# Two graph layers that hand their tiles to the expert layers inside SBUF, and one exponential where there were two

### Which function is being tuned?

```python
x = x + L0_gnn(layernorm(x))      # layers of 12, 12 and 1 heads, 20000 edges
x = x + L0_ffn(layernorm(x))      # 8 experts, top 2, silu, 768-256-768
x = x + L1_gnn(layernorm(x))      # layers of 4 heads x 512 and 1 head, self loops added
x = x + L1_ffn(layernorm(x))      # 8 experts, top 2, relu, 768-384-768, biases
# one attention layer, per head:
z = x @ W
e = leaky_relu(el[src] + er[dst], 0.2)          # el, er: dot products of z with two vectors
alpha = exp(e - max over dst) / sum over dst
out = segment_sum(alpha * z[src], dst)          # + z in L0, + bias
```

### What was edited?

Three things change together.

1. In a one-head layer (`g2`, `g4`) a finished target tile is not stored. `finish` writes it, with the residual already added, into `acc`. The residual `x` is loaded one tile at a time on SP (`load_residual`, from the moment that the row maxima are done), and DVE adds the bias to it beforehand, and `z` where the layer adds it (`ready_nodes`). DVE normalises a tile as soon as it is finished (`norm_nodes`), and PE transposes and routes it between the sums (`turn_nodes`, `route_nodes`, placed by `NODES_AT`). Only the last tile is left to `moe_tensor`. The constants of the expert layer are loaded there too.
2. `g3` doesn't load `x2`. Its `prep` adds the gathered expert outputs to `acc` (`add_outputs`), and normalises from there. So the projection runs while the later tiles are still gathered. SP loads the score vectors and part 1 of the weights ahead of the last expert's stores of `y_rows`. The store of heads 1 to 3 goes from POOL's queue to ACT's; ACT waits for two or four stored tiles before it first writes a staging buffer. There are three pairs of gather buffers (`YG`) and not four, in both expert layers.
3. In the wide layers DVE first takes the larger linear branch (`lean`: `max(rb0 + 0.8 el, rb1)`), ACT makes one exponential of it with bias `0.2 el`, and DVE multiplies by the counts.

`add_loops` (self loops for `g3` and `g4`) moves behind the routing of `m0`, and the load of `b2` behind `placed`.

```diff
+        NODES_AT = {3: [0], 4: [1], 5: [2, 3], 6: [4, 5], 7: [6], 8: [7], 9: [8]}
+        def load_residual(e, L, M):
+            e.wait_ge(L.r_ready, L.since["r_ready"] + 1)
+            e.dma_start(M.wr, M.router.rearrange("(k p) e -> p k e", p=128)).then_inc(M.c_in, 16)
...
+            with e.Fori(0, HT) as i:
+                for u in range(2):
+                    t = 2 * i + u
+                    e.wait_ge(L.out_done, L.since["out_done"] + t + 1)
+                    e.dma_start(M.rawt[u], by_tile(M.res)[:, t, :]).then_inc(M.x_in[u], 16)
...
             if L.H == 1:
+                load_residual(e, L, L.moe)
                 return
...
-            for u in range(2):
-                store_outputs(EX - 2 + u)
+            store_outputs(EX - 2)
+            if following is not None:
+                load_vectors(e, following)
+                e.wait_ge(M.w_free, EX - 1)
+                apart(e)
+                load_projection(e, following, 1)
+            store_outputs(EX - 1)
             if following is not None:
                 n = all_tiles(e, M)
                 e.wait_ge(M.w_free, EX)
...
-                if t >= 4:
-                    e.wait_ge(M.y_done, t - 3)
+                if t >= YG:
+                    e.wait_ge(M.y_done, t - YG + 1)
...
                         ins.then_inc(L.ag_ready, 1)
                         if j == 1 and not last:
                             turn_r(h + 1, 1 - u)
+                        if L.H == 1:
+                            for t in NODES_AT.get(j, []):
+                                turn_nodes(e, L.moe, t)
...
+        def turn_nodes(e, M, t):
+            if t == 0:
+                e.wait_ge(M.c_in, 128 if M.bias else 112)
+            e.wait_ge(M.prepped, t + 1)
+            for g in range(2):
+                e.wait_ge(M.xt_ready, 2 * t + g + 2)
+                for k in range(4 * g, min(CK, 4 * g + 4)):
+                    ins = e.transpose(banks[g][:, (k % 4) * P:(k % 4 + 1) * P],
+                                      M.xn[t % 2][:, k * 128:(k + 1) * 128], ident[0:P, 0:P])
+                ins.then_inc(M.tp_ready, 1)
+            if t > 0:
+                route_nodes(e, M, t - 1)
...
+                    if L.spill and c == 1 and isinstance(i, int) and i == 0:
+                        held = 2 * (u + 1)
+                        e.wait_ge(moes[0].stored, 16 * held)
+                        e.wait_ge(L.prepped, L.since["prepped"] + held)
...
-                    e.activation(L.e[j % 2][0], L.rb[u][:, 0, cols], ACT.Exp, bias=L.elr[:, s, bass.ds(h, 1)])
-                    e.activation(L.e[j % 2][1], L.rb[u][:, 1, cols], ACT.Exp, bias=L.el2[:, s, bass.ds(h, 1)]).then_inc(L.e_ready, 1)
+                    e.activation(L.e[j % 2], L.m[j % 2], ACT.Exp, bias=L.el2[:, s, bass.ds(h, 1)]).then_inc(L.e_ready, 1)
...
             def prep(t, u, i):
+                if L.spill:
+                    x = moes[0].acc[:, t, :]
+                    add_outputs(e, st, moes[0], t)
+                    e.wait_ge(moes[0].y_done, t + 1)
+                    norm_a(e, st, x, u, L.half_prep)
+                    e.wait_ge(L.x_free, L.since["x_free"] + t + 1)
+                    norm_b(e, st, L.xin[u], x, u, L.mid, L.since["mid"] + t + 1, L.prepped)
+                    return
...
+            def ready_nodes(j):
+                M, u = L.moe, j % 2
+                x = M.rawt[u]
+                if j == 0:
+                    e.wait_ge(M.c_in, 128 if M.bias else 112)
+                e.wait_ge(M.x_in[u], 16 * (j // 2 + 1))
+                st.add(e.tensor_tensor(x, x, M.rbias, ALU.add))
+                st.wait()
+                if L.add_z:
+                    st.add(e.tensor_tensor(x, x, L.z[:, j, 0:C], ALU.add))
+                    st.wait()
+            def norm_nodes(j):
+                M, u = L.moe, j % 2
+                x = M.acc[:, j, :]
+                e.wait_ge(L.out_done, L.since["out_done"] + 2 + j + 1)
+                norm_a(e, st, x, u, M.half_prep)
+                if 1 < j + 1 < T:
+                    ready_nodes(j + 1)
+                e.wait_ge(M.xt_ready, 2 * j + 1)
+                e.wait_ge(M.xn_out[u], 16 * (j // 2 + 1))
+                norm_b(e, st, M.xn[u], x, u, M.mid, j + 1, M.prepped)
...
             if L.H == 1:
+                ready_nodes(0)
                 head(0, 0, True, True, 0)
-                finish(0, 1)
+                for j in range(T):
+                    if j >= 2:
+                        finish(0, j // HT, [j % HT])
+                    norm_nodes(j)
                 return
```

More of the change, by code:

```diff
@@ L264, in graph_transformer @@
         z_heads = dram("z_heads", (4, N, 512))
[L265 removed]
+        raw = [dram(f"raw{i}", (N, C)) for i in range(2)] + [None, dram("raw3", (N, 2048)), None]
         x2 = dram("x2", (N, C))
@@ L390, in graph_transformer @@
                 held = (L.H - 1) * L.D
-                L.stage = [carve(S_AT + 4 * N + u * held, P, held).rearrange("p (h f) -> p h f", h=L.H - 1) for u in range(2)]
+                L.stage = [carve(ACC_AT + u * held, P, held).rearrange("p (h f) -> p h f", h=L.H - 1) for u in range(2)]
             else:
@@ new lines, in graph_transformer @@
+            at += CK * EX
+            M.steps = carve(at, P, LIST)
+            at += LIST
+            M.order = carve(at, P, EX)
+            M.run = carve(at + EX, P, EX)
+            at += 2 * EX
+            M.node = carve(at, P, 2 * T)
+            at += 2 * T
+            M.b1 = carve(at, 128, EX * M.IC).rearrange("p (e c) -> p e c", e=EX)
+            at = KEPT_AT
+            M.slot_i = carve(at, P, 2 * T).bitcast(I32)
+            M.gate = [carve(at + (2 + k) * T, P, T) for k in range(2)]
@@ L678, in moe_sync @@
                 load_projection(e, following, 0)
-            with e.Fori(0, T) as t:
+            for t in range(4):
                 e.wait_ge(M.y_done, t + 1)
                 e.dma_start(by_tile(M.dst)[:, t, :], M.acc[:, t, :]).then_inc(M.stored, 16)
-            if following is not None:
-                load_projection(e, following, 1)
+                if t % 2:
+                    e.wait_ge(M.stored, 16 * (t + 1))
+            with e.Fori(4, T) as t:
+                e.wait_ge(M.y_done, t + 1)
+                e.dma_start(by_tile(M.dst)[:, t, :], M.acc[:, t, :]).then_inc(M.stored, 16)
             e.wait_ge(M.stored, 16 * T)
@@ L718, in _ @@
             p_is_free(e, layers[4])
-            moe_sync(e, moes[1], layers[4], None)
+            moe_sync(e, moes[1], None)
         def gat_gpsimd(e, L):
-            if L.spill:
-                with e.Fori(0, HT) as i:
-                    for u in range(2):
-                        t = 2 * i + u
-                        e.wait_ge(L.z_ready, L.since["z_ready"] + RING + len(L.chunks) * (t + 1))
-                        e.dma_start(z_heads[1:L.H, :, :].rearrange("h (t p) f -> p t h f", p=P)[:, t, :, :],
-                                    L.stage[u]).then_inc(L.spilled[u], 16)
             def store(h):
@@ L795, in _ @@
             for M in moes:
-                e.sem_inc(M.raw_free, 2)
+                e.sem_inc(M.xt_ready, 3)
+                for u in range(2):
+                    e.sem_inc(M.xn_out[u], 16)
                 e.sem_inc(M.y_sb, 1)
@@ L1194, in keep @@
                     ins.then_inc(L.z_ready, 1)
+                if L.spill:
+                    e.wait_ge(L.z_ready, L.since["z_ready"] + RING + NC * (t + 1))
+                    e.dma_start(z_heads[1:L.H, :, :].rearrange("h (t p) f -> p t h f", p=P)[:, t, :, :],
+                                L.stage[u]).then_inc(L.spilled[u], 16)
             mid(0, 0)
@@ L1733, in head @@
                         finish(before, half, FINISH_AT[j % T])
+                        if L.H == 1 and j % T == 3:
+                            ready_nodes(1)
             if L.batched:
```

370 lines of the change are left out of this document (172 added, 198 removed).

### What does the profiler show before the change?

How to read it: one execution, slowest core, us unless ns; L and a number is a source line. 1 busy time by engine, 2 the same in 40 slices (tenths; PEclk the granted TensorE clock), 3 DMA queues, 4 the chain that set the end, 5 groups by cost and what they waited for, 6 DMA issues and landing times.

```text
span 3694.4 us, 46491 instructions
## 1 busy us (share of the span) xinstructions
PE 2956.7 (80%) x14613; PEld 2181.0 (59%) x14614; DVE 1927.8 (52%) x3671; ACT 1221.7 (33%) x1947; POOL 235.1 (6%) x267
## 2 busy tenths in 40 slices
PE   6875899996589999679459529979995998935995
PEld 4542788883268888445347414448884554525773
DVE  6744999973589997262341123476641335133013
ACT  1111688871167777131013201133320223001110
POOL 0000000000000000000001200000000000000112
PEclk9887899998789999889659859979997999956996
DMA  1011112112111121201225631122213110123535
GB/s 62 0 39 53 45 51 66 54 32 70 46 48 57 60 60 30 70 14 30 90 101 181 196 140 50 51 71 76 79 40 115 45 45 5 30 107 105 181 115 171
DMA packets 98430, 266.18 MB, mean 72 GB/s; under 512 B 23909, under 2 KB 36655, under 8 KB 95437
## 3 DMA queue, kind: packets, MB, share of 16 engines
q1 hardware_dynamic: 64661, 186.03, 13.8%
q0 software_dynamic: 31056, 71.02, 7.4%
q10 hardware_dynamic: 2600, 7.68, 0.5%
HBM read 196.80 MB, written 70.30 MB: 72 GB/s over the span
## 4 chain that ended last, share of the span: by engine, by line
PE 38%; DMA 10%; DVE 4%; issue 2%; ACT 1%; SPq 1%; POOL 1%; ACTq 0%; POOLq 0%; DVEq 0%
PE psum L968 16%; PE psum L887 11%; DMA arena<-raw 5%; PE psum L1087 4%; PE psum L1096 4%; DMA arena<-y_rows,arena 2%; DMA arena<-x 1%; DMA arena<-xn_rows,arena 1%; DVE arena L1631 1%; PE psum L877 1%; POOL arena L777 1%; PE psum L1069 1%; PE psum L1074 0%; DVE arena L1633 0%; ACT arena L1366 0%
## 5 line engine op out<-in xcount | busy, mean ns | idle before, releaser
L887 PE MATMUL psum<-arena 128*125 128x384 f32 (+1 forms) x1840 | 664.7, 521 | 0.0
L968 PE MATMUL psum<-arena 125*125 125x256 f32 (+3 forms) x2400 | 626.5, 421 | 26.3 <-DVE arena L1633 26.2
L995 PEld LDWEIGHTS psum<-arena 125*125 125x125 f32 x4800 | 584.0, 192 | 69.2 <-DVE arena L1628 15.0
L995 PE MATMUL psum<-arena 125*125 (+1 forms) x4800 | 571.4, 272 | 13.3 <-DVE arena L1628 13.3
L968 PEld LDWEIGHTS psum<-arena 125*125 125x125 f32 x2400 | 449.7, 189 | 197.9 <-DVE arena L1633 41.9
L887 PEld LDWEIGHTS psum<-arena 128*125 128x125 f32 x1840 | 347.4, 191 | 290.9 <-issue 121.9
L985 PE MATMUL psum<-arena,spread 126*125 126x313 f32 (+1 forms) x1344 | 443.1, 454 | 32.1 <-DMA arena<-r_rows 18.8
L1628 DVE SCALAR_TENSOR_TENSOR arena<-arena,edge_counts 125x625 f32<-125x625 f32 x480 | 381.7, 805 | 83.7 <-ACT arena L1282 83.6
L1574 DVE CUSTOM_DVE_ANT_0 arena<-arena,no_edge_bias 125x1250 bf16<-125x1250 f32 x270 | 392.7, 1454 | 44.5 <-DMA arena<-el_rows 41.6
L1269 ACT ACTIVATE arena<-arena,el 125x625 f32<-125x625 f32 x480 | 386.3, 806 | 38.5 <-DMA arena<-el_rows 38.5
L1282 ACT ACTIVATE arena<-psum,el 125x625 f32<-125x625 f32 x336 | 262.7, 782 | 208.1 <-PE psum L985 185.7
(11 more groups left out here) (211 smaller groups left out, 2731.8 us busy)
## 6 DMA issues: line engine op xcount, KB each, us to landing
arena<-el_rows SPq DMA_DIRECT2D x51, 610.4 KB
arena<-in_L_ffn_W SPq DMA_DIRECT2D x16, 1152.0 KB, 9.5
y_rows<-arena SPq DMA_DIRECT2D x47, 384.0 KB, 2.4
arena<-raw SPq DMA_DIRECT2D x40, 375.0 KB
arena<-r_rows SPq DMA_DIRECT2D x24, 610.4 KB
arena<-in_L_w SPq DMA_DIRECT2D x16, 768.0 KB, 6.4
arena<-in_L_gnn_W SPq DMA_DIRECT2D x4, 3072.0 KB, 13.1
raw<-arena POOLq DMA_DIRECT2D x40, 250.0 KB, 2.8
```

Of the source, the lines that this page charges most:

```text
L887: ins = e.matmul(bank[0:P, 0:w], L.xt[u][:, k, :], L.w_sb[:, k, at:at + w], start=(k == 0), stop=(k == L.KT - 1))
L968: ins = e.matmul(banks[2 + 2 * (j % 2) + c][0:P, 0:w], Ph[half][:, s, d * P:(d + 1) * P], (L.zh[u] if L.spill else L.z)[:, s, at:at + w], ...
L995: ins = e.matmul(banks[2 + half][0:P, d * 65:(d + 1) * 65], Ph[half][:, s, d * P:(d + 1) * P], L.z[:, s, h, :], start=(s == 0), stop=(s == ...
```

### What were the times without the change?

| what | value |
|---|---|
| time, median of 3 runs | 3683.69 us (3674.13 to 3684.68) |
| the profiled execution: its own time | 3696.11 us |
| its span, first to last instruction | 3694.4 us |
| PE / DVE / ACT busy | 80% / 52% / 33% of the span |
| mean granted TensorE clock | 0.881 of full speed |

### What did the forecast say?

PE is busy 80%, so gains lie where it stands still: behind the one-head sums and between `m0` and `g3`. 69 + 73 + 53 - 2 + 1 = 194; 3696.1 - 194 = 3502, less 12.4: 3490 us, range 3463 to 3532.

### Did it help?

New time over old: 0.9496, so faster.

| what | before | after |
|---|---|---|
| median of the runs | 3684.01 us | 3497.30 us (3485.92 to 3504.46, 4 runs) |
| ratio, after to before | | 0.9496, 95% interval 0.9466 to 0.9527 |
| span of the profiled execution | 3694.4 us | 3494.5 us |

The page after, its span and busy shares. PE does nearly the same work (2914.8 us here, 2956.7 before, in as many matmuls) in 200 us less.

The account below looks back on a forecast made before the run.

Parts of the forecast that it names:

- The stretches behind the sums go: In `m0` and `m1`, the 109.35 and 112.65 us between last sum and logits go; net gains 69 and 73 us.
- the three prices: Costs in each one-head layer: turns and routings between sums 19 us, the last tile 10, a wait at the head 11.
- The head's wait: Ahead of the first weights of `g2` and `g4`, DVE waits for constants and the first residual tile: 11 us, bounds 8 to 15.
- The stores wait: Last expert of `m0`: `y_rows` stores wait behind vectors and weights on SP's queue, delaying the second store 17 us.
- The first rival: Last expert of `m0`: vectors and weights leave room, stores go as before, 17 us more gained, 3473; chance 0.18.
- ACT's order in the projection: Projection of `g3`: PE waits about 1.4 us for ACT's chunk 0 copy in each of seven tiles, 10 us, bounds 0 to 15.
- Three gather buffers: End of `m1`: with one buffer less the next gather is issued a tile later; cost 2 us, bounds 0 to 8.
- One exponential: Weights of `g3`: one exponential on ACT gains 1 us, bounds 0 to 4, since DVE sets the first head's pace.
- Turns hold PE: Rival: in both one-head layers, turns between sums make PE wait for late links, 54 us in all, 3544; chance 0.10.
- nothing overlaps: Rival: DVE falls behind, most tiles are normalised after the sums, 90 us less gained, 3580; chance 0.07.
- Slower at half clock: Rival: short waits at turns drop the one-head sums to half clock, costing 248 us in both layers, 3738; chance 0.03.
- the hand-over to `g3`: From `m0` to `g3`: the projection starts earlier without the `x2` reload; net gain 53 us, bounds 40 to 75.

Follow-up runs that it names:

- `first_add_late`: The changed kernel with the first kept tile's additions moved from ahead of the first weights to just ahead of the division using them, one-head layers; 3467.15 us, ratio 0.9416.
- `sqrt_after_first_copy`: The changed kernel with ScalarE's square root for tile t+2 placed behind its first column block copy of tile t, four-head layer; 3486.88 us, ratio 0.9471.
- `route_twice`: The changed kernel with the twelve routing matmuls of each node tile done twice; 3542.75 us, ratio 0.9617.

### Why was the prediction right, and where it was off?

The time (3497) lies in the range and 7 us over the 3490 forecast. Step by step:

- **The stretches behind the sums go: right.** 71.1 and 75.5 us gained against 69 and 73. Of the three prices, the turns cost 154.35 - 139.87 = 14.5 us and not 19: 8 turns at 0.65 and 7 routings at 1.23 us are 13.8, so the 3 us for changes between sums and turns were not there. The last tile cost 10.9 (10). The head's wait cost 12.9 and 11.7 (11): the additions and weights came as counted, the loads in `g2` took 13.1 us from the last row maximum where 11.5 were counted, and `first_add_late` shows that it is a matter of order only.
- **The stores wait: right, and more than counted.** The second store went out at 2026.26 and not at 1996.99 + 6.2, a delay of 23 us; the working had 17. The mis-sized term is the landing of the first store, 27.95 us, where issue times and my rates for vectors, weights and store would have it land 22 us after 1996.99. Of the 6 us between them half a microsecond is a slip in the sum (2.05 MB at 114 GB/s are 18.0 us, not 17.5); where the rest comes from, no run shows. A gather on POOL's queue issued in the same stretch (1993.48) took 11.1 us to land, where one before takes 3.8: slowed, but not held until the vectors had landed. The first rival (the stores don't wait, 3473) falls. From the logits of `m0` to the projection 57.0 us were gained (63 forecast).
- **ACT's order in the projection: right.** 9.5 us against 10, of which 7.3 stand in the trace as PE's waits for the copy, and `sqrt_after_first_copy` shows the chain named: additions, statistics, square root, copy.
- **Three gather buffers: the mechanism was half seen.** Forecast 2 us (0 to 8), in the trace 12.4, on average over six executions 8.1, against the one trace of before. What the working left out is that SP's two new waits hold the stores back to the end; it costed one edit and not two. With both undone the end takes 60.6 to 61.3 us in four traces. With only the stores freed it took 63.2 and with only the buffers added 63.8, one trace each. So the 2 us for the buffers may have been right; how much each is worth alone is not settled, because the unedited end varies by 8.
- **One exponential: right, small.** 3.8 us in the stretch from `g3` to `g4`, of which undoing it takes back about 2; the rest is within the scatter of that stretch.
- **Turns hold PE, nothing overlaps:** both fall, by the windows in which PE is busy in 37.00 of 37.00 us (`g2`) and 135.00 of 135.00 us (`g4`).
- **Slower at half clock:** did not happen, but the reason given against it does not carry. It asked for idle stretches, and `route_twice` shows none in its sums and still loses the clock in places. What is lost there is some 12 us a layer, far from the 124 of that rival.

The sum is nearer than its terms. The stretches behind the sums, the experts of `m1` and the one exponential gained 8.1 us more than forecast, the hand-over to `g3` and the end 15.9 us less, and that they offset in part is luck.

### What carries over to other kernels?

When a step is moved in front of a busy engine's first instruction, put each of its waits at the last place that needs it: the same additions cost 26 us in two layers ahead of the first weights and nothing 13 weight tiles later. When loads are moved ahead of a store in one queue, count the engines that carry them and not only the bytes. And read a saving on an engine that does not set the pace as nothing: 83 us of ScalarE's work were worth about 2.

### What did the runs show of the hardware?

With the routing doubled the granted clock fell from 1.00 to a mean of 0.57 in 10 us in which PE was busy for 10.00, behind one tile of 6 transposes and 24 matmuls of 8 columns. With 12 such matmuls a tile it stayed at 1.00. The Trainium skill, TensorE: Matmul & The Clock Gate, section HAM oscillation, puts the return to half rate down to idle gaps between bursts. By that rule the doubled routing would have cost 14.5 us a layer; it cost 24, some 12 of them in slow rows, so here the measurement decides: the clock was lost where the profile shows no gap. The ends of matmuls in the profile are modelled, so that short pauses inside these rows can't be ruled out, and which part of the work between the sums brought the fall is not shown.
